# Two-layer kernel: experts picked from the logits, one ScalarE table for exp and log, projections and norm sums reordered, layer 1's first row reordered

### Which function is being tuned?

```python
xn = layernorm(x)
# layer 0 mixer: q, k, v = silu(short_conv(xn @ W)); q and k scaled to length 1 per head (16 heads of 8)
lr = softplus(xn @ Wlr.T + 1e-3)
for chunk of 16 tokens (32 chunks):
    k_h = softmax(k_t . W_in) * lr;  q_h = softmax(q_t . W_in)
    o_t = q_h . W_out + (causal q_h k_h) v_t;  W_out += k_h v_t
    twice: W_in += lr_in * attn(W_out, v_t, k_t);  W_out += lr_out * attn(W_in, k_t, v_t)
s = (layernorm_per_head(o) * (xn @ Wg.T)) @ Wo.T
# layer 0 experts: top 2 of 8
probs = softmax(xn @ W_router);  gates, idx = top_k(probs, 2);  gates /= gates.sum()
g = silu(sum over the 2 experts of gate * swiglu_expert(xn))
x = x + s * g
xn = layernorm(x)
# layer 1 mixer: a state-space scan
x_p, res = split(xn @ in_proj_w);  h = silu(causal_conv(x_p) + conv_b)
dlt, Bm, Cm = split(h @ x_proj_w);  delta = softplus(dlt @ dt_proj_w + dt_proj_b)
state = exp(delta * A) * state + delta * h * Bm;  y = sum_n state * Cm + h * D
s = (y * silu(res)) @ out_proj_w
# layer 1 experts: top 2 of 8 again, at most 640 tokens of each expert kept
x = x + s * silu(moe(xn))
```

### What was edited?

The experts are picked from the logits by maxima and equality on all 4,096 tokens at once (MAX8 and FIND_INDEX8 go), and the two weights come from one exp of the gap between the two logits. ACT loads a table set that holds exp and log wherever it loaded exp. In layer 0 the first two squares of the keys stand before the logits' exp, the ranks stand before three quarters of the norm sums, the values' last four projections before the queries' norm sums; the keys' reciprocal stands behind the values' convolution; the queries' squares and the gate copies are spread differently, the gate products use seven banks, the values are loaded in three parts, and PE waits for the experts' weights before step 3 and no longer before step 0. The slots are written before the tiles' experts. In layer 1 the low-rank product and the ranks stand ahead of the residual products, h takes its silu straight from PSUM, the residual's silu is taken in row 0, and the two diagonal matrices are built in row 0. Its limit of 640 is put on the rank before the sum over experts.

```diff
+        def gate_bank(b):
+            return (2, 3, 4, 5, 0, 1, 6)[b % 7]
...
-            return (6, 7, 7, 6)[g] if r == 0 else 7 if (r, g) == (1, 1) else 6
+            return (6, 7, 4, 5)[g] if r == 0 else 7 if (r, g) == (1, 1) else 6
...
-        def heads_load(eng, half, w, dst, done):
-
-            turn = 2 * (1, 0, 2).index(w) + half
-            for u in range(4):
-                eng.wait_ge(stored[4 * (turn % 2) + u], 16 * (turn // 2 + 1))
-            eng.dma_start(dst[half * 64:(half + 1) * 64, :, :],
-                          qkv_scr[w, 4 * half:4 * half + 4].rearrange("b (h e) t -> (b h) e t", h=H)).then_inc(done, 16)
+        def heads_load(eng, lo, hi, w, dst, done):
+
+            for b in range(lo, hi):
+                eng.wait_ge(stored[b], 16 * ((1, 0, 2).index(w) + 1))
+            eng.dma_start(dst[lo * H:hi * H, :, :],
+                          qkv_scr[w, lo:hi].rearrange("b (h e) t -> (b h) e t", h=H)).then_inc(done, 16)
...
+            heads_load(sp, 4, 6, 2, V, v_in)
+            heads_load(sp, 6, 8, 2, V, v_in)
...
-            def norms(n, sq, bank):
-
-                pe.wait_ge(squared, 4 * n + 4)
-                for e in range(HD):
-                    m = pe.matmul(ps[:, bank, :], ident[:], sq[:, e, :], start=(e == 0), stop=(e == HD - 1))
-                m.then_inc(norm2, 1)
+            def norms(n, sq, bank, pairs):
+
+                for k in pairs:
+                    pe.wait_ge(squared, 4 * n + k + 1)
+                    for e in (2 * k, 2 * k + 1):
+                        m = pe.matmul(ps[:, bank, :], ident[:], sq[:, e, :], start=(e == 0), stop=(e == HD - 1))
+                if k == 3:
+                    m.then_inc(norm2, 1)
...
-            norms(0, sq_k, 6)
+            norms(0, sq_k, 6, range(1))
             ranks(0)
+            norms(0, sq_k, 6, range(1, 4))
             for b in range(B):
                 low_rates(b)
+            pe.wait_ge(lr_copied, B)
             for b in range(4, B):
                 project(2 * B + b)
-            pe.wait_ge(lr_copied, B)
-            norms(1, sq_q, 7)
+            norms(1, sq_q, 7, range(4))
             for b in range(B):
                 pe.wait_ge(conv_done, NCU)
-                since(pe, gate_copied, b - 3)
-                pe.matmul(ps[:, 2 + b % 4, :], wproj[:, 3 * P:4 * P], xnT[:, b * L:(b + 1) * L], start=True, stop=True).then_inc(gate_ps, 1)
-
-            pe.wait_ge(slots_ready, 1)
-            pe.wait_ge(we_loaded, 16 * 3)
+                if b == 4:
+                    pe.wait_ge(slots_ready, 1)
+                since(pe, gate_copied, b - 6)
+                pe.matmul(ps[:, gate_bank(b), :], wproj[:, 3 * P:4 * P], xnT[:, b * L:(b + 1) * L], start=True, stop=True).then_inc(gate_ps, 1)
...
+                if after and not here:
+                    o_sums(c)
...
-                    if k == 0:
+                    if k == 0 and (here or not after):
                         o_sums(c)
 
             with pe.Fori(0, FIRST - 1) as c:
                 step(c, False)
+            pe.wait_ge(slots_ready, 2)
+            pe.wait_ge(we_loaded, 16 * 3)
...
             inner(0, 1)
-            pe.wait_ge(conv1_done, 2)
+            low_rank(0, 0)
+            ranks(1)
             inner(0, 2)
-            inner(0, 3)
-            pe.wait_ge(res_ready, 2)
-            low_rank(0, 0)
             pe.wait_ge(xd_copied, 1)
             delta(0, 0)
             delta(0, 1)
-            ranks(1)
+            inner(0, 3)
...
-            act.preload_act_table(ACT.Exp)
+            act.wait_ge(k_in, 32)
+            for k in range(2):
+                square(K, sq_k, 2 * k)
+            act.preload_act_table_set(EXP_AND_LOG)
             act.wait_ge(logits_ready, 1)
-            act.activation(route[0].lg, route[0].lg, ACT.Exp).then_inc(probs_ready, 1)
-            act.wait_ge(k_in, 32)
-            for k in range(4):
+            act.activation(best[:, 2, :], best[:, 2, :], ACT.Exp).then_inc(probs_ready, 1)
+            for k in range(2, 4):
                 square(K, sq_k, 2 * k)
             for b in range(4):
                 tap(2 * B + b)
...
             act.preload_act_table(ACT.Silu)
             for b in range(B):
                 lr_copy(b)
-            for b in range(B):
-                silu(2 * B + b)
-                if b < 4:
-                    tap(2 * B + b + 4)
-                k = b - 2
-                if 0 <= k < 4:
-                    if k == 0:
-                        act.wait_ge(q_in, 32)
-                    square(Q, sq_q, 2 * k)
-
+            for k in range(4):
+                silu(2 * B + k)
+                tap(2 * B + 4 + k)
+            act.wait_ge(q_in, 32)
+            for k in range(4):
+                square(Q, sq_q, 2 * k)
+                silu(2 * B + 4 + k)
             act.preload_act_table(ACT.Sqrt)
             norm_roots(1, 7)
-            act.preload_act_table(ACT.Exp)
+
+            def gate(b):
+                act.wait_ge(gate_ps, b + 1)
+                act.activation(gateT[:, b * L:(b + 1) * L], ps[:, gate_bank(b), :], ACT.Copy).then_inc(gate_copied, 1)
+
+            act.preload_act_table_set(EXP_AND_LOG)
+            act.wait_ge(lr_stored, 16)
+            for b in range(3):
+                gate(b)
             act.wait_ge(lr_in, 1)
             o.link(act.activation(LR[:], LZ, ACT.Abs))
             o.link(act.activation(LR[:], LR[:], ACT.Exp, scale=-1.0))
             act.activation(LR[:], LR[:], ACT.Ln, bias=1.0).then_inc(lr_log, 1)
-            act.wait_ge(lr_stored, 16)
-            for b in range(B):
-                act.wait_ge(gate_ps, b + 1)
-                act.activation(gateT[:, b * L:(b + 1) * L], ps[:, 2 + b % 4, :], ACT.Copy).then_inc(gate_copied, 1)
-
-            act.preload_act_table(ACT.Exp)
-            act.wait_ge(v_in, 32)
+            for b in range(3, B - 1):
+                gate(b)
+            act.preload_act_table_set(EXP_AND_LOG)
+            gate(B - 1)
...
-            act.preload_act_table(ACT.Exp)
-            taps1(0, 0, 0)
+            act.preload_act_table(ACT.Silu)
+            for g in range(GD):
+                act.wait_ge(inp_ps, g + 1)
+                act.activation(h1[0][:, g, :], ps[:, in_bank(0, g), :], ACT.Silu, bias=conv_b1[:, g:g + 1]).then_inc(h1_ready, 1)
+            act.preload_act_table_set(EXP_AND_LOG)
             act.wait_ge(logits_ready, 2)
-            act.activation(route[1].lg, route[1].lg, ACT.Exp).then_inc(probs_ready, 1)
+            act.activation(best[:, 2, :], best[:, 2, :], ACT.Exp).then_inc(probs_ready, 1)
...
                 silu_res(r, s, 1)
+                act.preload_act_table_set(EXP_AND_LOG)
...
+                        if n == 4 and c == 0:
+                            for g in range(GD):
+                                res_silu(g)
...
-            taps1(0, 0, 1)
-            silus(0, 0)
+            def res_copy(g):
+
+                act.wait_ge(inp_ps, GD + g + 1)
+                act.activation(res1[0][:, g, :], ps[:, in_bank(0, GD + g), :], ACT.Copy).then_inc(conv1_done, 1)
+
+            def res_silu(g):
+
+                act.wait_ge(conv1_done, g + 1)
+                act.activation(res1[0][:, g, :], res1[0][:, g, :], ACT.Silu).then_inc(res_ready, 1)
+
             xd_copy(0, 0)
             for g in range(GD):
                 softplus_parts(0, 0, g)
             softplus_exp(0, 0)
             softplus_log(0, 0)
+            for g in range(GD):
+                res_copy(g)
...
-                o.link(dve.tensor_reduce(lmx[:], lg, AX_X, ALU.max))
-                tt(lg, lg, bc(lmx[:], 2, E), ALU.subtract).then_inc(logits_ready, 1)
+                eq, others = prod[:, 0], prod[:, 1]
+                first, second, gap, pick = (best[:, n, :] for n in range(4))
+
+                def one_hot(j, src, top):
+
+                    o.link(tt(eq, src, bc(top, 2, E), ALU.is_equal))
+                    o.link(tt(eq, eq, bc(down_e[:], 1, NT), ALU.mult))
+                    o.link(dve.tensor_reduce(pick, eq, AX_X, ALU.max))
+                    o.link(tt(oh[:, j], bc(down_e[:], 1, NT), bc(pick, 2, E), ALU.is_equal))
+
+                o.link(dve.tensor_reduce(first, lg, AX_X, ALU.max))
+                one_hot(0, lg, first)
+                o.link(dve.scalar_tensor_tensor(others, oh[:, 0], LOWEST, lg, ALU.mult, ALU.add))
+                o.link(dve.tensor_reduce(second, others, AX_X, ALU.max))
+                tt(gap, second, first, ALU.subtract).then_inc(logits_ready, 1)
+                one_hot(1, others, second)
+                tt(mask, oh[:, 0], oh[:, 1], ALU.add).then_inc(mask_ready, 1)
                 dve.wait_ge(probs_ready, layer + 1)
-                o.link(dve.tensor_reduce(lmx[:], lg, AX_X, ALU.add))
-                o.link(dve.reciprocal(lmx[:], lmx[:]))
-                o.link(tt(lg, lg, bc(lmx[:], 2, E), ALU.mult))
-                for i in range(NT):
-                    o.mark(dve.max(top[:, i, :], lg[:, i, :]))
-                o.wait()
-                for i in range(NT):
```

(90 more changed lines are left out.)

### What did one profiled run look like?

How to read it: one execution, slowest core, us unless ns; L and a number is a source line. 1 busy time by engine, 2 the same in 40 slices (tenths; PEclk the granted TensorE clock), 3 DMA queues, 4 the chain that set the end, 5 groups by cost and what they waited for, 6 DMA issues and landing times. The chain is left out here.

```text
span 1330.5 us, 15940 instructions
## 1 busy us (share of the span) xinstructions
PE 1002.1 (75%) x3654; PEld 580.4 (44%) x3655; DVE 1224.0 (92%) x2277; ACT 718.4 (54%) x1364; POOL 701.5 (53%) x637
## 2 busy tenths in 40 slices
PE   3865347878878887787577576668899889898874
PEld 2522335555555555555445532233444444444431
DVE  7998799999999999999997779989999899989999
ACT  5654015555555555555334565457667666766741
POOL 5038732333333333333210017789789778878885
PEclk9687558889889889999877598789999899999988
DMA  9749141000000000000162124455445444543346
GB/s 304 217 115 310 58 134 41 21 20 22 21 24 18 24 16 21 24 18 18 52 204 64 32 103 129 143 141 176 159 152 182 162 140 172 163 156 139 137 150 191
DMA packets 106772, 145.49 MB, mean 109 GB/s; under 512 B 26348, under 2 KB 82425, under 8 KB 101857
## 3 DMA queue, kind: packets, MB, share of 16 engines
q1 hardware_dynamic: 90816, 114.51, 27.2%
q0 software_dynamic: 10240, 25.32, 5.9%
q10 hardware_dynamic: 5664, 5.11, 1.2%
HBM read 112.26 MB, written 39.04 MB: 114 GB/s over the span
## 5 line engine op out<-in xcount | busy, mean ns | idle before, releaser
L2126 DVE TENSOR_TENSOR ps<-ps,cv 128x512 f32<-128x512 f32 x256 | 162.4, 679 | 1.9 <-DMA cv<-bc_scr 1.9
L1160 PE MATMUL ps<-Q,ident 128*128 128x512 f32 x206 | 115.2, 649 | 24.2 <-DVE Q L2144 7.5
L985 PE MATMUL ps<-wd_a,xn 128*128 x576 | 93.9, 313 | 42.8 <-ACT xn L1374 42.8
L1392 ACT ACTIVATE x<-x 128x128 f32<-128x128 f32 (+1 forms) x127 | 32.2, 278 | 143.3 <-DVE x L1953 65.0
L782 POOL DMA_INDIRECT y_tok<-xnT,meta x72 | 72.7, 1010 | 61.6 <-ACT xnT L1380 48.9
L965 PE MATMUL ps<-wg_a,xnT 128*128 x144 | 90.9, 717 | 17.5 <-issue 11.2
L985 PEld LDWEIGHTS ps<-wd_a,xn 128*128 128x128 f32 x576 | 79.2, 213 | 56.8 <-issue 55.3
L995 PE MATMUL ps<-x,ident 128*128 128x64 f32 x512 | 73.7, 297 | 29.1 <-DMA wu_a<-in_wu_a 12.3
L760 POOL DMA_INDIRECT slots_x<-xn,sl_put x64 | 75.2, 1174 | 37.9 <-issue 18.9
L791 POOL TENSOR_TENSOR xn<-xn 128x512 f32<-128x512 f32 x24 | 30.3, 1264 | 120.7 <-DVE x L1947 111.0
L995 PEld LDWEIGHTS ps<-x,ident 128*128 128x128 f32 x512 | 73.0, 217 | 43.4 <-issue 33.4
(11 more groups left out here) (383 smaller groups left out, 3041.0 us busy)
## 6 DMA issues: line engine op xcount, KB each, us to landing
cv<-bc_scr SPq DMA_DIRECT2D x64, 512.0 KB
xn<-bc_scr SPq DMA_DIRECT2D x24, 1024.0 KB
O<-bc_scr SPq DMA_DIRECT2D x8, 1024.0 KB
slots_x<-O POOLq DMA_DIRECT2D x28, 260.0 KB, 5.6
qkv_scr<-wg_a SPq DMA_DIRECT2D x24, 256.0 KB
xnT<-slots_x SPq DMA_DIRECT2D x72, 64.0 KB
x<-in_x SPq DMA_DIRECT2D x8, 512.0 KB, 6.4
y_tok<-slots_x SPq DMA_DIRECT2D x2, 2048.0 KB, 13.8
```

The source lines that it names most:

```text
L985: m = pe.matmul(ps[:, 0, 0:D], hidT[:, k, f * P:(f + 1) * P], wd_a[:, bass.ds(off + f * D, D)], start=(f == 0), stop=(f == FC - 1))
L1160: pe.matmul(ps[:, 4, :], ident[:], yc_of(c, n), start=(n == 0), stop=(n == NS - 1)).then_inc(y0_used, 1)
L2126: tt(dBu(g), ps[:, 2 + g, :], b_rows[:, n % 4, :], ALU.mult).then_inc((inject0, b_used)[g], 1)
```

### How fast was the old version?

| | |
|---|---|
| time, median of 3 runs (lowest to highest) | 1335.31 us (1335.1 to 1335.4) |
| the profiled execution: its own time, its span | 1332.25 us, 1330.5 us |
| busy: DVE, PE, ACT, POOL | 92%, 75%, 54%, 53% of the span |
| `dispatch(0)`, first to last DVE instruction | 59.76 to 85.01 us |
| `dispatch(1)`, first to last DVE instruction | 771.80 to 792.48 us |
| first chunk step; steps 1 to 3 begin about every | 120.05 us; 18.4 us |
| step 0: DVE waits for ACT's first exp | 2.64 us |
| layer 0's scatters on POOL, first to last | 85.85 to 181.9 us |
| first scan of the rows of layer 1 | 796.42 us |

### What was expected?

The prediction took DVE, 92% busy, to bound the kernel. Savings of 17 us in layer 0, 6 us in layer 1 up to its first row and 9 us in the rows summed to 32 us, giving 1303 us, range 1291 to 1316.

### Did it help?

The kernel now needs 1.6% less time.

The changed kernel takes 1314.27 us (median of 4 runs, 1311.56 to 1317.08) against 1335.2 us before: ratio 0.9841, 95% interval 0.982 to 0.9862. That is 21 us less, where 32 were forecast; the time lies in the forecast's range of 1291 to 1316 us. The profiled executions have spans of 1330.5 us before and 1311.6 us after, so the traces show 18.9 of the 21 us.

A forecast was written before the change was run, and what follows sets the result against it.

The forecast's parts named there:

- three terms: Savings forecast for layer 0 (17 us), layer 1's head (6 us) and layer 1's rows (9 us), 32 us in all.
- The heads of the layers: Layer 0 was to save 17 to 18 us, and layer 1 up to its first row 6 us.
- a choice of experts about 7 us shorter: Layer 0, copied logits to mask on DVE: 6.2 us instead of 13.0, 6.8 less, 6 us counted for the chain.
- 3.3 us of waiting for the queries' root: Layer 0: the queries' root should be ready when DVE asks, saving the longer of two waits, 3.3 us.
- 2.6 us for the first exp behind the gate copies: Layer 0: ACT's first exp no longer stands behind all the gate copies, saving 2.6 us.
- 5.7 us for the experts' weights: Layer 0: PE's first products no longer wait for the experts' weights, saving 5.7 us.
- 6 us in layer 1: Dispatch falls from 20.7 to about 13 us, but row 0 needs delta, whose softplus ends 5 to 6 us sooner.
- the steps should keep their gain: Layer 0's chunk steps: scatters end near 171 us, before step 4's tiles are wanted, so no gain is lost.
- The rows: Layer 1's rows: log and exp in one set drop two loads of 1.28 us per row, given 9 us.
- The rival: Joint table reloads in each of 24 routed steps, costing 31 us, rows gain nothing: 1343 us; slower by over 0.2%: 0.02.

### Why was the prediction right in direction and 11 us too good?

The time lies in the range of 1291 to 1316 us, but 1303 was forecast from three terms, and one of them failed.

**The heads of the layers, up to layer 0's step 1 and layer 1's row 0: right.** I forecast 17 to 18 us in layer 0 from four terms (a choice of experts about 7 us shorter, 6 us on the path; 3.3 us of waiting for the queries' root; 2.6 us for the first exp behind the gate copies; 5.7 us for the experts' weights) and 6 us in layer 1. The traces show 17.7 us by step 1: 9.2 by the first step, close to the choice's 6 and the root's 3.3, and 8.5 within it, close to the two waits' 2.6 and 5.7. Layer 1 gained 7.8 us between the start of its dispatch and its first row. The choice from the logits to the mask is 6.0 us instead of 13.0. The main cause of the gain is this shorter choice with ACT's exp off its chain: with the old choice put back alone the kernel took 1332.2 us, 0.9976 of the kernel before, against 0.9841 for the whole change. In that run's trace 21.4 us are lost by layer 1's first row: about 10 are the choice's own instructions, and 6 are longer waits for ACT's exp, which the new order of ACT puts later.

**Given back at step 4: not forecast.** I wrote that the steps should keep their gain. 2.1 us were lost between steps 1 and 4, 1.7 of them in one wait. The changed kernel puts PE's o-sums (the sums of a step's output) ahead of the first expert tile in step 3, so the tile's products come later; ACT waits for them, and DVE for ACT:

```profile
188.32 0.29 DVE L1909 TENSOR_REDUCE Z3K<-x 128x8 f32<-128x128 f32 x1 [2.09 <-ACT x L1404]
```

Before, that wait was 0.38 us. This is read from the traces; no run put the o-sums back.

**The rows: wrong by 13.5 us, and this is the whole shortfall.** For layer 1's eight rows I gave 9 us to the two table loads of 1.28 us per row that one set for log and exp saves; the rows took 4.5 us longer instead. (The traces fall 13.1 us short of the forecast, the timed runs 11.) The set does save the loads: seven loads at the log and the seven behind it are gone from the trace, and where the log stood DVE's waits in row 3 fell from 5.55 us (1.73 and 3.82) to 3.03 us (2.06 and 0.97). The Trainium skill says the same in ScalarE: Activation LUTs, Table sets: the hidden batching unit, where log followed by exp costs one load in the set that holds both; the trace agrees. But the change also makes the remaining load explicit and puts it right behind the silu of the next row's residual. Before, it came by itself in front of the next exp, behind the copy of an expert's piece, for which PE waits. So one load moved by one place costs PE 1.4 us of idle time in row 3 (2.53 us instead of 1.10), then part of the next 5.6 us at the lower clock. The low-rank product, from which the next row's B and C rows come, starts 2.9 us later, counted from that silu, and ACT's wait for it grew from 9.9 to 22.5 us over the rows. SP stores its result ahead of a load of B rows for the row still running, so DVE waited 7.2 us for B rows instead of 1.9. Its waits for ACT's decays stayed at 19.2 us (18.9 before), though two loads per row were gone.

With only this load moved behind the copy the kernel took 1298.85 us (0.9717 of before), and the rows 505.8 us: 13.7 us less than with the early load and 9.2 less than before. With the joint table taken out of the rows the kernel took 1313.1 us, as much as with it, and the rows 519.3 us. So the step that failed was to price the removal of loads without asking where the remaining load would stand and who waits behind it; the prediction gives its place no price. That the 9.2 us meet the forecast 9 so closely is partly luck: against the kernel with two tables the well-placed joint table saves 13.5 us, and in both runs row 1 was over 4 us longer than in the changed kernel, mostly by a wait for POOL whose cause is open.

**The rival: didn't come about.** I feared a table reloaded once more in each of the 24 routed steps. ACT makes two loads in each of them before the change and after it, and the lead of 15.6 us at step 4 is still 15.5 us at the end of layer 0.

**Left open.** How the 17.7 us of layer 0 split in the timed runs: with the weights' wait put back, DVE waited 7.7 us in the profiled execution, but the times, 1310.9 to 1326.3 us, don't show it apart from the spread. And how much of the choice's gain is its shorter chain and how much the exp that no longer stands in it: with the old choice DVE waited 7.7 us for the exp instead of the 1.7 before the change, because the new order of ACT puts other work ahead of it. No run has the old order with the new choice.

### What carries over to other kernels?

A table load has a place as well as a price. When loads are merged, put the one that stays right in front of the first instruction that needs the new table, behind short copies that another engine waits for; here that place was worth some 15 us (1298.85 us instead of 1314.27). When two engines run their programs in order and feed each other, look at who waits behind an instruction before adding 1.3 us in front of it, even on an engine that is busy half of the time (ACT 53% here). The same goes for the engine that issues DMAs: here a load stood in its program behind a store of the next row, and waited for all that the store waited for.

### What did the runs show of the hardware?

A short wait of PE could cost more than itself. In row 3, in the stretch behind PE's 2.53 us of idle time the mean granted clock was 0.72 of full speed in the changed kernel, so part of it ran at the lower of the two levels, 1.2 instead of 2.4 GHz; in the kernel with the load behind the copy PE was idle for 1.10 us and the clock stayed at 1.00. The stretches of both (us; busy time and instructions of PE, PEld, DVE, ACT, POOL; clock; DMA share; GB/s), the changed kernel first:

```profile
998.60:1004.20 5.60, 5.60 (x11) 2.71 (x12) 5.60 (x8) 2.92 (x5) 4.98 (x5) 0.72 0.00 0
```

```profile
998.81:1002.90 4.09, 4.09 (x11) 1.99 (x12) 4.09 (x6) 4.08 (x6) 4.01 (x4) 1.00 0.02 6
```

The length of the wait alone does not decide it. In the changed kernel the same 2.53 us of idle time stand at this place in rows 2, 3, 5 and 6. The clock behind it was 0.72, 0.70 and 0.74 in rows 3, 5 and 6, but in row 2 it stayed at 1.00:

```profile
937.96:943.50 5.54, 5.54 (x14) 2.64 (x15) 5.54 (x8) 2.81 (x5) 5.17 (x6) 1.00 0.04 14
```

The four runs of the changed kernel fall in the order of their mean granted clock: 0.882 with 1311.56 us, 0.878 with 1313.33, 0.874 with 1315.21, 0.868 with 1317.08, though DVE is the busy engine. Other kernels here don't keep this order: with the load behind the copy 0.881 went with 1299.99 and with 1305.82 us, and 0.878 with 1297.80.

A switch of tables took ACT 1.31 us in these rows, from the end of the silu at 996.71 us to the start of the next activation at 998.02. The Trainium skill, ScalarE: Activation LUTs, What ACT_TABLE_LOAD costs, gives about 2.66 us with a drain for each switch. The trace shows no such drain here, and the measured 1.31 us decides.
